# Requesting spilled tiles earlier, and moving the dt chain behind the first B and C convolutions, in an eight-core Mamba-2 layer with gated FFN

**Trace summary.** How to read it: one execution, slowest core, us unless ns; L and a number is a source line. 1 busy time by engine, 2 the same in 40 slices (tenths; PEclk the granted TensorE clock), 3 DMA queues, 4 the chain that set the end, 5 groups by cost and what they waited for, 6 DMA issues and landing times.

```text
span 4029.8 us, 56463 instructions; the slowest of 8 cores (3986.2 to 4029.8 us)
## 1 busy us (share of the span) xinstructions
PE 3712.6 (92%) x22330; PEld 1964.6 (49%) x22330; DVE 1750.3 (43%) x3581; ACT 1012.3 (25%) x1215; POOL 151.9 (4%) x228
## 2 busy tenths in 40 slices
PE   5577799999999999999999999999999999999999
PEld 4344445555555555555555555544444444444444
DVE  5334446667666666666666666640000010010011
ACT  4222233433333333333333333330000000000000
POOL 0000000000000000000000000000000000000000
PEclk9788899999999999999999999999999999999999
DMA  8544445655555555555555555567644765555552
GB/s 236 123 111 110 118 114 138 138 144 144 143 144 144 143 144 144 143 144 137 139 137 143 145 139 143 141 132 171 138 94 86 191 145 115 127 130 115 129 126 67
DMA packets 154354, 545.50 MB, mean 135 GB/s; under 512 B 16946, under 2 KB 49730, under 8 KB 116706
## 3 DMA queue, kind: packets, MB, share of 16 engines
q0 software_dynamic: 30832, 255.43, 34.4%
q1 hardware_dynamic: 114034, 277.96, 20.6%
q10 hardware_dynamic: 9216, 8.39, 0.7%
HBM read 726.79 MB, written 69.73 MB: 198 GB/s over the span
## 4 chain that ended last, share of the span: by engine, by line
PE 60%; DVE 18%; DMA 8%; issue 7%; ACT 5%; SPq 1%; DVEq 0%; ACTq 0%
PE bank L319 35%; PE bank L1131 22%; DVE cacc L501 6%; DMA nb<-scr_y 5%; DVE dd L871 4%; DMA xt<-x_oth 2%; ACT L505 2%; DVE cacc L498 1%; DVE bst L358 1%; DVE y L975 1%; DVE yg L980 1%; DVE xdec L889 1%; DMA xt<-x_win 1%; ACT hbc L431 1%; ACT sq L990 1%
## 5 line engine op out<-in xcount | busy, mean ns | idle before, releaser
L319 PE MATMUL bank<-xn,wr 128*128 128x512 bf16 (+2 forms) x13984 | 2664.5, 349 | 104.6 <-ACT hbc L431 95.0
L319 PEld LDWEIGHTS bank<-xn,wr 128*128 128x128 bf16 x13984 | 1366.4, 99 | 1253.7 <-issue 138.2
L1131 PE MATMUL bank<-nr,wo 128*128 128x512 bf16 x4096 | 886.0, 380 | 8.1 <-issue 8.1
L1131 PEld LDWEIGHTS bank<-nr,wo 128*128 128x128 bf16 x4096 | 401.1, 98 | 492.9 <-issue 11.2
L1144 DVE TENSOR_TENSOR tmpo<-bank,gl 128x512 f32<-128x512 f32 x64 | 44.3, 692 | 1156.1 <-PE bank L1131 1156.0
L501 DVE SCALAR_TENSOR_TENSOR cacc<-hbc,convw_sb,cacc 128x1056 f32<-128x1056 f32 (+2 forms) x240 | 320.4, 1335 | 25.4 <-DVE cacc L501 0.5
L924 DVE SCALAR_TENSOR_TENSOR stt<-stt,eal,bank 128x64 f32<-128x64 f32 x896 | 211.7, 277 | 48.5 <-DVE stt L924 1.8
L871 DVE TENSOR_SCALAR dd<-lbc,nacs 128x128 f32<-128x128 f32 x1024 | 206.4, 281 | 0.0
L73 POOL DMA_DIRECT2D wr<-w_in_s x145 | 109.0, 753 | 2452.9 <-PE bank L319 2431.0
L505 ACT ACT_TABLE_LOAD x72 | 92.4, 1283 | 378.3 <-DVE cacc L501 356.8
L1010 DVE SCALAR_TENSOR_TENSOR nb<-nb,nw_sb,rstd 128x1024 bf16<-128x1024 bf16 x64 | 82.2, 1285 | 233.6 <-DMA nb<-scr_y 217.0
(11 more groups left out here) (117 smaller groups left out, 1558.0 us busy)
## 6 DMA issues: line engine op xcount, KB each, us to landing
wr<-w_in_s POOLq DMA_DIRECT2D x145, 1024.0 KB, 9.4
lbc<-scr_acs SPq DMA_DIRECT2D x64, 1024.0 KB, 5.0
wo<-w_out_s POOLq DMA_DIRECT2D x32, 2048.0 KB, 15.8
wr<-w_ffn_s POOLq DMA_DIRECT2D x32, 1024.0 KB, 8.5
xt<-x_win SPq DMA_DIRECT2D x9, 2048.0 KB, 18.2
xt<-x_oth SPq DMA_DIRECT2D x8, 2048.0 KB, 10.1
gcb<-scr_G SPq DMA_DIRECT2D x64, 256.0 KB, 7.7
gcb<-scr_C SPq DMA_DIRECT2D x64, 256.0 KB, 7.8
```

The costliest lines, as they stand in the source:

```text
L319: f = lambda e, k=k, last=last: e.matmul(pb[:, 0:n], wsb[:, k * 128:(k + 1) * 128], xn[:, k * W + c0:k * W + c0 + n], start=(k == 0), stop ...
L1131: f = lambda e, k=k: e.matmul(pb[:, :], wo[o % 3][:, k * 128:(k + 1) * 128], nrm(k, hf * 512, 512), start=(k == 0), stop=(k == 63), skip_g ...
```

**Starting point.**

- Time, median of 3: 4192.8 us (4032.61 to 4299.4)
- Profiled execution, its own time: 4031.34 us
- Span of its slowest core (core 3): 4029.8 us
- TensorE products, busy: 3712.6 us (92%)
- VectorE / ScalarE busy: 1750.3 us (43%) / 1012.3 us (25%)
- TensorE's mean granted clock, cores 0 to 7: 0.967 to 0.974
- Stage of the B and C slabs: about 100 to 515 us
- Head blocks: about 515 to 2690 us
- FFN; output projection: to 3138 us; to the end

**Reference program.**

```python
xn = layernorm(x)
gate, hBC, dt = split(xn @ in_proj_w.T, [8192, 8192 + 2048])       # + 128 heads of dt
hBC = silu(causal_conv4(hBC) + conv_b); hs, B, C = split(hBC, [8192, 1024])
dt = softplus(dt + dt_bias); A_cs = cumsum(-exp(A_log) * dt)        # by chunk
y = ssd(hs * dt, B, C, A_cs) + D * hs                               # in-chunk and carried states
y = y * silu(gate); y = y * rsqrt(mean(y*y by group of 1024) + EPS) * norm_weight
s = y @ out_proj_w.T
# routing: softmax over the mean of xn of the whole sequence (tokens 611 to 2046)
g = silu(xn @ W.T + b + routed_lora(xn))
return x + s * g
```

**Modification.** Each other-half tile's transfer, statistics, normalization and sum were put at steps 10, 10, 13 and 20 of a period of 18; they now stand at 22, 35, 38 and 43 of a period of 20, and the first tile's transfer is issued ahead of the stage. The y block's transfer stood with its scaling at step 16 and is now issued at step 4 (in the last round, where blocks follow every 4 steps, 6 steps ahead). The dt slab's last piece comes after those of B0 and C0, the convolutions of B0 and C0 stand ahead of the dt chain, and the tables made from dt move from steps 1, 3, 5, 6 to 9, 13, 15, 17. `dtr` no longer shares its bytes with the staging buffers of B and G, which get their own; G is stored in two halves. The three slab loads behind the first pieces are issued together.

```diff
-        dtr = at("dtr", W, F32, Z + 50720)
+        dtr = at("dtr", W, F32, Z + 54304)
+        btst = at("btst", T, BF16, Z + 50720)
+        gstg = [at("gstg0", 512, BF16, Z + 52768), at("gstg1", 512, BF16, Z + 35360)]
...
-        for si in range(3):
+        for si in (1, 2, 0):
             first_piece(si, 2)
             first_take()
+        for _ in range(3):
+            load_slab()
...
-        btst, gstg = gsil
-        s = A.op(lambda e: e.activation(acol_sb[:, :], alog_sb[:, :], AF.Exp), c_ld)
-        acol_tok = V.op(... acol_sb ..., s)
+        b_tok = [conv(64, W, bf[:, :], hb_ev["B0"], ())]
+        c_tok = [conv(72, T, cf_[:, 0:T], hb_ev["C0"], (), 1, 3)]
         s = V.op(... dtmp <- dtr ..., dt_ev[-1], *own_ln)
+        acol_tok = A.op(lambda e: e.activation(acol_sb[:, :], alog_sb[:, :], AF.Exp), c_ld)
...
-        b_tok = [conv(64, W, bf[:, :], hb_ev["B0"], ())]
...
-        c_tok = [conv(72, T, cf_[:, 0:T], hb_ev["C0"], (), 1, 3)]
...
-        def other_tile():
+        def other_load():
             ti = oth.pop(0)
-            n = 10 + ti
             xb = ti % 2
             ld = pxt[xb].go(SY, xt[xb][:, :], x_oth[ti * 128:(ti + 1) * 128, :], xt_free[xb],
                             *((fl["dt_pe"], fl["pe"], acs_st, eh_tok, el_tok) if xb == 1 else ()))
-            s = stats(n, xb, ld)
-            pending.append((n, xb, ld, s))
+            loaded.append((10 + ti, xb, ld))
+        def other_stats():
+            n, xb, ld = loaded.pop(0)
+            pending.append((n, xb, ld, stats(n, xb, ld)))
...
-        put(1, tables, dtr, 128, dtT, False, dt_tok)
-        put(3, tables, acs, 128, nacs, True, acs_tok)
-        put(5, tables, dec, 0, decT, False, dec_tok)
-        put(6, window_flag)
-        put(7, b_tokens, 0)
-        put(9, g_products, 0)
+        put(2, b_tokens, 0)
+        put(5, g_products, 0)
+        put(9, tables, dtr, 128, dtT, False, dt_tok)
+        put(13, tables, acs, 128, nacs, True, acs_tok)
+        put(15, tables, dec, 0, decT, False, dec_tok)
+        put(17, window_flag)
...
-        for j in range(8):
-            put(10 + 18 * j, other_tile)
-            put(13 + 18 * j, other_norm)
-            put(20 + 18 * j, other_sum)
+        other_load()
+        put(6, other_stats)
+        put(9, other_norm)
+        put(14, other_sum)
+        for j in range(7):
+            put(22 + 20 * j, other_load)
+            put(35 + 20 * j, other_stats)
+            put(38 + 20 * j, other_norm)
+            put(43 + 20 * j, other_sum)
...
+        def norm_load(b):
+            i = b % 2
+            tk["nl%d" % i] = pnl[i].go(SY, nb[i][:, :], scr_y[b], tk["yg_st"][(b, 0)], tk["yg_st"][(b, 1)],
+                                       pns[i].now())
         def side_norm(b):
             i = b % 2
-            ld = pnl[i].go(SY, nb[i][:, :], scr_y[b], tk["yg_st"][(b, 0)], tk["yg_st"][(b, 1)], pns[i].now())
+            ld = tk["nl%d" % i]
...
             for c in range(8):
                 gap = SPB if r < 7 else 4
+                put(s0 + gap * c + (4 if r < 7 else 10), norm_load, 8 * r + c)
                 put(s0 + gap * c + 16, side_norm, 8 * r + c)
```

More of the change, by code:

```diff
@@ L234, in build_nc @@
         NR1 = 27
-        zer = at("zer", 512, F32, Z + 55328)
+        zer = at("zer", 128, F32, Z + 30208)
+        btst = at("btst", T, BF16, Z + 50720)
+        gstg = [at("gstg0", 512, BF16, Z + 52768), at("gstg1", 512, BF16, Z + 35360)]
         FZ = Z + 16384
@@ L295, in build_nc @@
         w_ld = []
-        w_free = []
+        w_free = {}
         group_free = [None, None]
@@ L303, in load_slab @@
                 return
-            w_ld.append(pw[i % 4].go(GP, wr[i % 4][:, :], slabs[i], w_free[i - 4] if i >= 4 else None))
+            w_ld.append(pw[i % 4].go(GP, wr[i % 4][:, :], slabs[i], w_free.get(i - 4)))
         for _ in range(3):
@@ L339, in slab @@
                 if ci == len(cols) - 1:
-                    w_free.append(tok)
+                    w_free[i] = tok
                     load_slab()
@@ L449, in first_piece @@
             if ci == 2:
-                w_free.append(tok)
-                load_slab()
+                w_free[si] = tok
             later.append((p, take, ci, pb, tok))
@@ L511, in build_nc @@
         bf, cf_ = hsT
-        btst, gstg = gsil
         own_ln = (xt_free[0], xt_free[1], xt_free[2])
-        s = A.op(lambda e: e.activation(acol_sb[:, :], alog_sb[:, :], AF.Exp), c_ld)
-        acol_tok = V.op(lambda e: e.tensor_scalar(acol_sb[:, :], acol_sb[:, :], -1.0, None, ALU.mult), s)
+        b_tok = [conv(64, W, bf[:, :], hb_ev["B0"], ())]
+        c_tok = [conv(72, T, cf_[:, 0:T], hb_ev["C0"], (), 1, 3)]
         s = V.op(lambda e: e.scalar_tensor_tensor(dtmp[:, :], dtr[:, :], -1.0, dtr[:, :], ALU.mult, ALU.min),
                  dt_ev[-1], *own_ln)
+        acol_tok = A.op(lambda e: e.activation(acol_sb[:, :], alog_sb[:, :], AF.Exp), c_ld)
         s = A.op(lambda e: e.activation(dtmp[:, :], dtmp[:, :], AF.Exp), s)
         dl = A.op(lambda e: e.activation(dtmp[:, :], dtmp[:, :], AF.Ln, bias=bone[:, 0:1]), s)
-        b_tok = [conv(64, W, bf[:, :], hb_ev["B0"], ())]
+        acol_tok = V.op(lambda e: e.tensor_scalar(acol_sb[:, :], acol_sb[:, :], -1.0, None, ALU.mult), acol_tok)
         s = V.op(lambda e: e.scalar_tensor_tensor(dtr[:, :], dtr[:, :], 0.0, dtmp[:, :], ALU.max, ALU.add), dl)
@@ L542, in build_nc @@
                         .broadcast_to((128, 1024)), el_st, *own_ln)
-        z_st = pz.go(SY, scr_n0.rearrange("n (j c) -> n j c", j=16),
-                     zer[:, :].rearrange("n (o c) -> n o c", o=1).broadcast_to((128, 16, 512)), c_v)
+        z_st = pz.go(SY, scr_n0.rearrange("n (j c) -> n j c", j=64),
+                     zer[:, :].rearrange("n (o c) -> n o c", o=1).broadcast_to((128, 64, 128)), c_v)
         tb_free = [None, None]
@@ L573, in window_flag @@
             fl["pe"] = tok
-        pBt, pGt, pCt = port("Bt"), port("Gt"), port("Ct")
-        bc = {"b": None, "g": None, "c": None, "bt": tr_free[0], "b_pe": None, "bt_pe": None}
+        pBt, pGt, pCt = port("Bt"), [port("Gt0"), port("Gt1")], port("Ct")
+        bc = {"b": None, "g0": None, "g1": None, "c": None, "bt": tr_free[0], "b_pe": None, "bt_pe": None}
         bc["c"] = pCt.go(SY, scr_C[0], cf_[:, 0:T], c_tok[0])
@@ L580, in build_nc @@
         oth = list(range(8))
-        pending = []
-        def other_tile():
+        pending, loaded = [], []
+        def other_load():
             ti = oth.pop(0)
-            n = 10 + ti
             xb = ti % 2
@@ L607, in b_tokens @@
                 tok = PE.op(f) if j == 7 else PE.mute(f)
-            bc["bt"] = V.op(lambda e: e.tensor_copy(btst[:, :], pbf), tok, bc["b"], fl["dt_pe"])
+            bc["bt"] = V.op(lambda e: e.tensor_copy(btst[:, :], pbf), tok, bc["b"])
             bc["b"] = pBt.go(SY, scr_B[g], btst[:, :], bc["bt"])
@@ L622, in g_products @@
                 g_free[hf] = V.op(lambda e, hf=hf, p=p: e.tensor_tensor(
-                    gstg[:, hf * 512:(hf + 1) * 512].rearrange("s (c l) -> s c l", c=4),
+                    gstg[hf][:, :].rearrange("s (c l) -> s c l", c=4),
                     bank[p][:, :].rearrange("s (c l) -> s c l", c=4),
                     cmask_sb[:, :].rearrange("s (o l) -> s o l", o=1).broadcast_to((128, 4, 128)),
-                    ALU.mult), tok, bc["g"], fl["dt_pe"])
+                    ALU.mult), tok, bc["g%d" % hf])
+                bc["g%d" % hf] = pGt[hf].go(SY, scr_G[g][:, hf * 512:(hf + 1) * 512], gstg[hf][:, :], g_free[hf])
             bc["b_pe"] = tok
-            bc["g"] = pGt.go(SY, scr_G[g], gstg[:, :], g_free[0], g_free[1])
         side = {}
@@ L652, in build_nc @@
                 put(s0 + 32, g_products, g)
-        for j in range(8):
-            put(10 + 18 * j, other_tile)
-            put(13 + 18 * j, other_norm)
-            put(20 + 18 * j, other_sum)
+        other_load()
[7 more added lines that the diff above has]
+            put(43 + 20 * j, other_sum)
         for g in range(1, 8):
-            u = g % 2
             run(slab(THIRDS, take_hbc(THIRDS, "B%d" % g, 0)))
@@ L664, in build_nc @@
         g_products(7)
-        bc_all = [bc["b"], bc["g"], bc["c"]]
+        bc_all = [bc["b"], bc["g0"], bc["g1"], bc["c"]]
         for left in sorted(side):
```

**After the run.** The edit saved 5.5% of the run time.

The changed kernel takes 3812.81 us (3811.71 to 4474.32, 4 runs); the kernel before took 4114.46 us beside it (4032.61 to 4299.4, 4 runs). The ratio is 0.945, with a 95% interval of 0.9422 to 0.9477: 5.5% faster, some 220 us. Some executions of either kernel run hundreds of us longer with half of the chip or more at a lower granted clock; every ratio, and every time given from here on, leaves them out, which is why the ratio differs from that of the medians. The profiled execution took 3811.71 us, with a span of 3810.1 us on core 3, the same core as before.

The account below looks back on a forecast made before the run. TensorE's stream was taken to bound both the B and C stage and the head blocks. From 4031 us, 116 of head-block waits, 40 of clock and 85 in the B and C stage gave 3790 us, between 3700 and 3940.

Parts of the forecast that it names:

- the y block's earlier request: Head blocks: 3.2 us taken from VectorE per y block removes almost all of TensorE's 116 us of scan waits.
- The clock's part of it: Head blocks: some 40 us more as the clock recovers, estimated from 2% of granted clock over 1,900 us.
- the B and C stage: 80 us of tile transfer and perhaps 20 us of early dt chain go, some 15 us return: 85 us gained.
- Tiles two to eight: B and C stage: each later tile's transfer holds the chain about 10 us, within some 80 us for eight tiles.
- The first tile: B and C stage: its transfer holds the chain 18.9 us, within the some 80 us expected to go for eight tiles.
- The dt chain's new place: B and C stage: perhaps 20 us of the early dt chain go.
- The 15 us that were to come back: B and C stage: some 15 us lost again, since statistics of 4.9 us still stand ahead of some convolutions.
- The strongest rival: Early requests queue behind slabs and scan tables: some 6 us for each of 56 blocks, 336 us, about 4130 us; slower: 0.02.

**Why the prediction was right, and which term was mis-sized.**

The forecast was 3790 us between 3700 and 3940; measured were 3812.81 us, with 220 us gained where 241 were forecast.

**The main cause is the y block's earlier request.** The forecast said that in the head blocks VectorE stands 3.2 us for each spilled y block, that TensorE's transposes wait 2.1 us behind it, and that asking earlier removes nearly all of it. In the changed kernel TensorE has no such wait left (115.6 us of them before), its idle time in the head blocks fell from 123.6 to 2.7 us, and the span from the first head block to the end shrank by 164 us, for 156 forecast. The kernel before with only this request moved took 3864.1 and 3865.5 us, at least 174 us less than without it.

**The clock's part of it was real.** The forecast added 40 us for the granted clock to the 116 us of waits, since blocks with waits ran at a mean of 0.98 and those without at 1.00. After, the head blocks run at 1.00, and TensorE's busy time over nearly the same number of products there is 43.7 us shorter (2053.3 and 2009.7 us). How much clock a wait of 2 us costs is not a constant, though. With the y request put back into the changed kernel, the profiled execution (3932 us) had waits of 1.9 us each but a clock of 0.99 to 1.00.

**Mis-sized: the B and C stage, 85 us forecast, 55.5 us gained.** The forecast counted 80 us for eight tiles' transfers and 20 us for the earlier dt chain, less 15 us that statistics ahead of convolutions were to cost. TensorE's idle time in the stage fell by 44 us only. The other 12 us came from the products' busy time, as the mean clock rose from 0.84 to 0.87; the forecast had no term for the clock here. Of its terms:

- Tiles two to eight were worth 63 us, where their part of the 80 was about 61: with the tiles' requests put back the kernel took 3876.1 us.
- The first tile gave nothing, and this is where the forecast's mechanism failed. Its request was moved ahead of its use in program order, but still stood behind the dt chain's stores in an in-order queue. One of those, the store of zeros, had been recut from 2048 pieces of 512 elements to 8192 of 128, which neither the description of the change nor the forecast mentions, and the request behind it took 21.3 us instead of 6.3. The tile landed at 188 us in both kernels. With the store of zeros put behind the tile the kernel took 3790 us; with the tile asked for ahead of the dt chain it took 3774 to 3779 us. The 23 and 34 to 38 us so gained bracket the 30 us by which the stage was overrated.
- The dt chain's new place took away the waits that it was aimed at: TensorE's waits for the tables made from dt fell from 19.1 to 3.5 us. But the late first tile took their place. VectorE comes to its statistics 16 us earlier and waits that much longer for the same landing, and TensorE's longest wait there grew from 22 to 37 us. With the requests of the tiles and the y blocks both put back, so that the dt chain's place, the buffers, the slab loads, the tiles' steps and the recut store stay changed, the kernel took 1.0025 (1.0007 to 1.0043) of the time before, about 10 us more. What the new place is worth without the recut store was not tried.
- The 15 us that were to come back agree in size only. TensorE waits 18.4 us that it did not wait before, but at the tiles' sums, for ScalarE's normalization, and not for convolutions behind statistics.

The 63 us less the 10 us are 53, near the 55.5 measured, and the rest of the change on top of the y request alone gave 52 us (3864.8 to 3812.8). That the total came within 23 us of the forecast is in part luck, as the head blocks gave 8 us more than forecast and the B and C stage 30 us less.

**The strongest rival did not occur.** It was that early requests hold up weight slabs and scan tables in the queue and on the transfer engines. Transfers did slow down where they are not waited for (a y block lands in 12.3 us instead of 3.9, a weight slab in 12.4 instead of 9.4), but neither TensorE nor VectorE waits for any transfer in the head blocks.

**Open.** The y request was worth at least 174 us taken alone and 113 to 169 us put back. In the kernel before, neighbouring cores start their head blocks 10 to 13 us apart, in the changed kernel with the y request put back 2 to 4 us apart, and on most cores the y blocks' transfers are waited for less (119 to 148 us against 143 to 165 from 800 to 2500 us). Whether the cores' offset is the reason was not tried, and it can't be the whole of it: of the cores with the request put back, two (2 and 3) start 2.4 us apart like the others, and yet TensorE waits 94 and 98 us there for the scan's scaling, where it waits 68 to 73 us on the other six.

**What to carry to other kernels.**

Where an in-order engine meets the wait for a transfer just ahead of work that another engine needs, move the request ahead by more than the transfer takes when everything else is in flight, and check on the queue's own rows that it really goes out there: an early place in the program is worth nothing behind another request that holds the queue. A transfer that becomes three times as long costs nothing if nobody stands waiting for it. Moving work forward to a place where its data are not yet there only moves the wait onto the engine earlier.

**What the runs showed of the hardware that was not expected.**

A request of 256 KB held SyncE's queue for 21.3 us behind a store of 4 MB in pieces of 512 bytes; behind the same 4 MB in pieces of 2 KB, in the kernel before, the same request held it for 6.3 us. With another request put next behind the small pieces it was that one that took 27.7 us, so the long request goes with the store ahead of it. In all six kernels with the small pieces it took 21.3 to 27.7 us, in the two with the large ones 6.3 and 6.5 us. That the size of the pieces is the reason is argued and not shown, as no run changed it alone. The three weight slabs that the change requests together are not the reason: they had landed by 152 us, and from 152.4 to 153.6 us, just as the store goes out, the transfer engines moved nothing. A fourth slab, requested at 159 us instead of 171, was in flight. The Trainium skill, DMA: Bandwidth & Descriptors, section Issuing engines are not separate DMA queues, calls the time to start a DMA "usually small relative to the DMA itself"; this case's trace shows an exception of 21.3 us.
